# Attention with rotary embedding: another order of the rotated dimensions, key evicted ahead of exponentials, score tile of 384 first

## What was changed

- The host's weight order and tables stay; the split of the q and k weights into high and low parts, done on chip during the first feed-forward block, now writes the columns in an order in which the halves to be swapped are blocks of 32, in two instructions per piece instead of one. The biases and the cos and sin tables are loaded in 16-row pieces to match, in that block as well.
- A swap is four transfers of 32 partitions instead of eight of 16.
- The first score tile of a slot is the one of 384, the second that of 512.
- ScalarE evicts q and k of p+2 and makes the high part of k of p+1 ahead of the exponentials of the last two query tiles, and those two follow each other; the high part of q now comes ahead of the first of its copies of transposed probabilities (copy_pt 2).
- VectorE makes the low part of q ahead of the second of its two copies (copy_pt 3).

```diff
...
-    def piece(self, c):
+    def parts(self, c):
         w, at = c // 4, slice((c % 4) * self.QUARTER, (c % 4 + 1) * self.QUARTER)
-        return self.stage[w][:, at], self.g.wide[2 * w][:, at], self.g.wide[2 * w + 1][:, at]
+        src, hi, lo = self.stage[w][:, at], self.g.wide[2 * w][:, at], self.g.wide[2 * w + 1][:, at]
+        if self.NAMES[w] not in "qk":
+            return [(src, hi, lo)]
+        before = lambda ap: ap.rearrange("p (h b f i) -> p f h b i", b=2, f=2, i=16)
+        after = lambda ap: ap.rearrange("p (h f b i) -> p f h b i", b=2, f=2, i=16)
+        return [(before(src)[:, f], after(hi)[:, f], after(lo)[:, f]) for f in range(2)]
 
     def load_weight(self, sp, w):
         sp.dma_start(self.stage[w][:].rearrange("p (c n) -> p c n", c=PAIRS if self.NAMES[w] == "o" else DC),
...
@@ -775,20 +782,33 @@
 
     def load_tokens(self, sp):
         sp.dma_start(self.x[:], self.x_dram[0].rearrange("(i p) d -> p i d", p=P)).then_inc(self.x_in, 16)
-        sp.dma_start(self.bq[:], self.io["a_bq"]).then_inc(self.bias_in, 16)
-        sp.dma_start(self.g.bk[:], self.io["a_bk"]).then_inc(self.bias_in, 16)
+
+    def load_rows(self, sp, pairs, head, done):
+        for dst, src in pairs:
+            for f in range(2):
+                for b in range(2):
+                    to, at = head * ADH + f * 32 + b * 16, head * ADH + b * 32 + f * 16
+                    sp.dma_start(dst[to:to + 16], src[at:at + 16]).then_inc(done, 16)
+
+    def load_biases(self, sp, head):
+        self.load_rows(sp, ((self.bq, self.io["a_bq"]), (self.g.bk, self.io["a_bk"])), head, self.bias_in)
+
+    def load_rope(self, sp, head):
+        self.load_rows(sp, ((self.g.cos, self.io["cos"]), (self.g.sin, self.io["sin"])), head, self.rope_in)
 
     def high(self, act, step):
         for c in (2 * step, 2 * step + 1):
             act.wait_ge(self.w_in[c // 4], 16)
-            src, hi, _ = self.piece(c)
-            self.nc.scalar.copy(hi, src).then_inc(self.w_hi, 1)
+            for src, hi, _ in self.parts(c):
+                last = self.nc.scalar.copy(hi, src)
+            last.then_inc(self.w_hi, 1)
 
     def low(self, eng, ops, step, turn):
         c = 2 * step + turn
         eng.wait_ge(self.w_hi, c + 1)
-        src, hi, lo = self.piece(c)
-        ops.tensor_tensor(lo, src, hi.bitcast(F32), ALU.subtract).then_inc(self.w_lo[turn], 1)
+        for src, hi, lo in self.parts(c):
+            last = ops.tensor_tensor(lo, src, hi.bitcast(F32), ALU.subtract)
+        last.then_inc(self.w_lo[turn], 1)
 
     def statistics(self, dve):
         nc = self.nc
...
@@ -909,6 +929,10 @@
                             load_x(unit(k, i - 1 + RX))
                     if ahead and first:
                         ahead.load_weight(sp, i)
+                    if ahead and first and i >= 2:
+                        ahead.load_biases(sp, i - 2)
+                    if ahead and last and i in (1, 2):
+                        ahead.load_rope(sp, i - 1)
                     if ahead and last and i == 0:
                         for h in range(2):
                             hold(g, sp, out_s[h].sem, out_s[h].at(1, 0))
...
@@ -1161,16 +1185,16 @@
             at += WIDTH[hk[1]]
     FULL = sum(WIDTH)
     X_LOAD, X_TURN, XRES, OUT0, LEAD, AHEAD = 4, 5, 1, 4, 4, 5
-    UNITS = (((3, 0),), ((2, 0),), ((1, 0), (0, 2 * P)))
+    UNITS = (((2, 0),), ((3, 0),), ((1, 0), (0, 2 * P)))
     n = lambda x: f"att_{x}"
     c = lambda x, per, credit=0: Count(sem(n(x)), per, credit)
     one = lambda x: sem(n(x))
-    tab_in, bias_in, bo_mm, bo_s, cos_s = (one(x) for x in ("tab", "out_bias_in", "bo_mm", "bo", "cos"))
+    tab_in, rope_in, bo_mm, bo_s, cos_s = (one(x) for x in ("tab", "rope_in", "bo_mm", "bo", "cos"))
     x_in, xres_in, out_s = c("x_in", 16), c("xres_in", 16), c("out", 16, 16)
     stats_s, mom_s, veps_s, rstd_s, xn_s = c("stats", TT + 1, -1), c("moments", TT), c("veps", 1), c("rstd", 1), c("xn", TT)
     xt_mm, xhi_s, xlo_s = c("xt_mm", DC), c("xhi", DC), c("xlo", DC)
     z_mm, z_s, sin_s, sum_s, hi_s, lo_s = ([c(f"{x}_{w}", NP) for w in "qk"] for x in ("z_mm", "z", "sin", "sum", "hi", "lo"))
-    swap_s = [c(f"swap{i}", 64 * NP) for i in range(2)]
+    swap_s = [c(f"swap{i}", 32 * NP) for i in range(2)]
     s_mm, mask_s, max_s, exp_s = c("s_mm", 3 * NP), c("mask", 3 * NP), c("max", 4 * NP), c("exp", 8 * NP)
     inv_s, row_s, spread_s = c("inv", 2 * NP), c("row", 16 * NP), c("spread", 32 * NP)
     pt_mm, pta_s, ptv_s, pv_mm = c("pt_mm", 5 * NP), c("pta", 3 * NP), c("ptv", 2 * NP), c("pv_mm", NP)
...
@@ -1265,10 +1289,10 @@
         @block.sync
         def _(sp):
             tiles = lambda dram, j: dram[j].rearrange("(i p) d -> p i d", p=P)
-            for dst, src in ((cos[:], io["cos"]), (sin[:], io["sin"]), (masked[:], io["masked"]), (bo[:], io["a_bo"])):
+            for dst, src in ((masked[:], io["masked"]), (bo[:], io["a_bo"])):
                 sp.dma_start(dst, src).then_inc(tab_in, 16)
-            sp.dma_start(raw_wo, io["a_Wo"].rearrange("(c p) n -> p c n", p=P)).then_inc(bias_in, 16)
-            sp.dma_start(bvc[:], io["a_bv"][0].rearrange("(q p) -> p q", p=P), allow_slow_non_contiguous=True).then_inc(bias_in, 16)
+            sp.dma_start(raw_wo, io["a_Wo"].rearrange("(c p) n -> p c n", p=P)).then_inc(tab_in, 16)
+            sp.dma_start(bvc[:], io["a_bv"][0].rearrange("(q p) -> p q", p=P), allow_slow_non_contiguous=True).then_inc(tab_in, 16)
             for h, value in x_ready:
                 sp.wait_ge(h, value)
 
...
@@ -1276,8 +1300,7 @@
                 for part in z_s:
                     need_held(sp, part, j, u + 1)
                 for at in range(0, P, 32):
-                    for a, b in ((at, at + 16), (at + 16, at)):
-                        sp.dma_start(zs[a:a + 16, u % 2], z[b:b + 16, u % 2]).then_inc(swap_s[u % 2].sem, 16)
+                    sp.dma_start(zs[at:at + 32, u % 2], z[at ^ 32:(at ^ 32) + 32, u % 2]).then_inc(swap_s[u % 2].sem, 16)
 
             def rows(j, u):
                 need_held(sp, inv_s, j, 2 * u + 2)
...
@@ -1323,7 +1346,7 @@
             def rotate(j, u, i):
                 m = u % 2
                 if i == 1:
-                    pool.wait_ge(swap_s[m].sem, swap_s[m].at(j, 128 * (u // 2 + 1)))
+                    pool.wait_ge(swap_s[m].sem, swap_s[m].at(j, 64 * (u // 2 + 1)))
                 nc.gpsimd.tensor_tensor(z[:, m, i, :], z[:, m, i, :], cos[:], ALU.mult)
                 nc.gpsimd.tensor_tensor(zs[:, m, i, :], zs[:, m, i, :], sin[:], ALU.mult).then_inc(sin_s[i].sem, 1)
                 pool.wait_ge(sin_s[i].sem, sin_s[i].at(j, u + 1))
...
@@ -1470,12 +1493,12 @@
                     copy_pt(j, p - 1, 1)
                 if p == X_TURN and not t.last:
                     recentre(j + 1)
-                if t.has(p - 1):
-                    copy_pt(j, p - 1, 3)
                 if t.first and p == -1:
                     first_queries()
                 if t.has(p + 1):
                     query_low(j, p + 1)
+                if t.has(p - 1):
+                    copy_pt(j, p - 1, 3)
                 if p == X_LOAD and not t.last:
                     statistics(j + 1, range(TT))
                     moments(j + 1)
...
@@ -1548,26 +1572,25 @@
                 if p == X_TURN + 1 and not t.last:
                     x_high(j + 1)
                 if t.has(p):
+                    exps(j, p, 2)
                     exps(j, p, 3)
-                    exps(j, p, 2)
                 if t.has(p - 2):
                     high_part(j, p - 2)
                 if t.has(p + 2):
                     evacuate(j, p + 2, 0)
+                if t.has(p + 1):
+                    high(j, p + 1, 1)
+                if t.has(p + 2):
+                    evacuate(j, p + 2, 1)
                 if t.has(p):
                     exps(j, p, 1)
-                if t.has(p + 2):
-                    evacuate(j, p + 2, 1)
+                    exps(j, p, 0)
                 if t.has(p + 1):
-                    high(j, p + 1, 1)
-                if t.has(p):
-                    exps(j, p, 0)
+                    high(j, p + 1, 0)
                 if t.has(p - 1):
                     copy_pt(j, p - 1, 2)
                 for u in t.values()[0:1]:
                     values(j, u)
-                if t.has(p + 1):
-                    high(j, p + 1, 0)
                 if p == X_TURN and not t.last:
                     normalise(j + 1)
                 for u in t.values()[1:]:
```

More of the change, by code:

```diff
@@ L761, in __init__ @@
             one(x) for x in ("x_in", "stats", "moments", "veps", "rstd", "xn", "xt_mm", "xhi", "xlo"))
-        self.bias_in, self.bqs_s = one("bias_in"), one("bqs")
+        self.bias_in, self.rope_in, self.bqs_s = one("bias_in"), one("rope_in"), one("bqs")
         self.stage = [sb(f"a_stage_{w}", [P, 2048]) for w in self.NAMES]
@@ L800, in statistics @@
             nc.vector.bn_aggr(self.mv[:, i, :], self.stats[:, i, :]).then_inc(self.mom_s, 1)
-        dve.wait_ge(self.bias_in, 32)
```

(17 more changed lines are left out.)

## What the kernel has to compute

```python
def _rope(t):
    ...
    t1, t2 = (t[..., :D // 2], t[..., D // 2:])
    return jnp.concatenate([t1 * cos - t2 * sin, t1 * sin + t2 * cos], axis=-1)
...
q = x @ Wq + bq
kv = x @ Wkv + bkv
k, v = jnp.split(kv, [H * DQK], axis=-1)          # H = 16 heads of 64
q = _rope(q.reshape(b, s, H, DQK).transpose(0, 2, 1, 3))
k = _rope(k.reshape(b, s, H, DQK).transpose(0, 2, 1, 3))
v = v.reshape(b, s, H, DV).transpose(0, 2, 1, 3)
scores = jnp.einsum('bqhd,bkhd->bhqk', q, k) * (1.0 / np.sqrt(DQK))
scores = jnp.where(causal[None, None], scores, -jnp.inf)
probs = jax.nn.softmax(scores, axis=-1)
out = jnp.einsum('bhqk,bkhd->bqhd', probs, v)
return out.transpose(0, 2, 1, 3).reshape(b, s, H * DV) @ Wo + bo
```

## Baseline

| what | value |
|---|---|
| median of three runs | 2814.93 us (2807.67 to 2826.64) |
| profiled execution's own time | 2816.98 us, its span 2815.2 us |
| TensorE busy over the span | 2515.8 us (89%) |
| VectorE, ScalarE, GpSimd busy | 62%, 54%, 52% |
| stretch 1300 to 1600 us, inside the attention | PE 278.80, DVE 200.46, ACT 202.68, POOL 209.03 of 300 us; granted clock 0.99 |

### Its profile

How to read it: one execution, slowest core, us unless ns; L and a number is a source line. 1 busy time by engine, 2 the same in 40 slices (tenths; PEclk the granted TensorE clock), 3 DMA queues, 4 the chain that set the end, 5 groups by cost and what they waited for, 6 DMA issues and landing times. The chain is left out here.

```text
span 2815.2 us, 53216 instructions
## 1 busy us (share of the span) xinstructions
PE 2515.8 (89%) x16856; PEld 1883.7 (67%) x16856; DVE 1754.2 (62%) x3255; ACT 1526.2 (54%) x3853; POOL 1459.5 (52%) x1264
## 2 busy tenths in 40 slices
PE   7986997799999999999999998999999896986899
PEld 5752676577777777677777776777777774753576
DVE  6741676566666666666766666666676665751376
ACT  2321443566666666666666766666666662321243
POOL 1100543667666677676676766767667671100243
PEclk9998999899999999999999999999999999998999
DMA  7469543233333333333333333333333335359543
GB/s 235 163 232 382 194 149 115 56 61 81 66 73 80 63 72 65 69 81 65 70 66 73 82 63 70 80 59 81 63 72 81 62 66 192 122 196 395 194 147 107
DMA packets 252346, 326.68 MB, mean 116 GB/s; under 512 B 60704, under 2 KB 205728, under 8 KB 247968
## 3 DMA queue, kind: packets, MB, share of 16 engines
q1 hardware_dynamic: 252064, 323.24, 41.5%
HBM read 211.98 MB, written 44.04 MB: 91 GB/s over the span
## 5 line engine op out<-in xcount | busy, mean ns | idle before, releaser
L1524 ACT ACTIVATE att_prob<-att_ps_s,att_nmax 128x512 f32<-128x512 f32 (+3 forms) x1024 | 532.4, 528 | 391.2 <-DVE att_nmax L1424 377.4
L1327 POOL TENSOR_TENSOR att_z_sb<-att_z_sb,sh_vT 128x512 f32<-128x512 f32 x255 | 330.4, 1296 | 554.5 <-DMA att_zs<-att_z_sb 554.5
L1655 PE MATMUL att_ps_p<-sh_ident,att_prob 128*128 128x128 f32 x2560 | 388.9, 276 | 39.1 <-DVE att_probT L1438 18.4
L1424 DVE TENSOR_REDUCE att_nmax<-att_ps_s 128x2 f32<-128x1024 f32 (+3 forms) x512 | 410.0, 822 | 13.2
L1328 POOL TENSOR_TENSOR att_zs<-att_zs,att_sin 128x512 f32<-128x512 f32 x255 | 362.7, 1422 | 0.0
L1655 PEld LDWEIGHTS att_ps_p<-sh_ident,att_prob 128*128 128x128 f32 x2560 | 293.0, 140 | 82.8 <-ACT att_probT L1539 36.8
L1330 POOL TENSOR_TENSOR att_z_sb<-att_z_sb,att_zs 128x512 f32<-128x512 f32 x255 | 335.2, 1315 | 20.0
L1666 PE MATMUL att_ps_p<-att_probT,att_v_sb 128*64 128x512 f32 (+3 forms) x2048 | 307.7, 443 | 1.5 <-ACT att_probT L1539 1.5
L1641 PE MATMUL att_ps_s<-att_kT_hi,att_qT_hi 64*128 64x256 f32 (+2 forms) x1024 | 195.0, 376 | 107.7 <-ACT att_prob L1524 84.6
L1438 DVE COPY att_probT<-att_ps_p 128x512 f32<-128x512 f32 x256 | 175.7, 686 | 161.1 <-PE att_ps_p L1655 160.9
L1539 ACT COPY att_probT<-att_ps_p 128x512 f32<-128x512 f32 x384 | 229.7, 602 | 59.4 <-PE att_ps_p L1655 58.9
(11 more groups left out here) (199 smaller groups left out, 5553.6 us busy)
## 6 DMA issues: line engine op xcount, KB each, us to landing
att_zs<-att_z_sb SPq DMA_DIRECT2D x1024, 64.0 KB, 2.3
ffn_w<-in_e_W SPq DMA_DIRECT2D x56, 1024.0 KB, 13.6
att_R<-inverse_sums SPq DMA_DIRECT2D x256, 128.0 KB, 3.4
ffn_wg<-in_e_Wg SPq DMA_DIRECT2D x24, 1024.0 KB, 14.9
x_normalised_transposed<-dis_b_xnT SPq DMA_DIRECT2D x32, 512.0 KB, 2.9
dis_b_x<-in_x SPq DMA_DIRECT2D x16, 512.0 KB, 4.1
ex_w<-in_e_W SPq DMA_DIRECT2D x8, 1024.0 KB, 12.3
ex_wg<-in_e_Wg SPq DMA_DIRECT2D x8, 1024.0 KB, 15.8
```

The source lines that it names most:

```text
L1327: nc.gpsimd.tensor_tensor(z[:, m, i, :], z[:, m, i, :], cos[:], ALU.mult)
L1424: nc.vector.tensor_reduce(nmax[:, p % 2, qt, :], ps[:, :, at:at + (qt + 1) * P], AX.X, ALU.max, negate=True)\
L1524: nc.scalar.activation(prob[:, p % 2, hh, PLACE[qt]], ps[:, hh, at:at + (qt + 1) * P], ACT.Exp, bias=nmax[:, p % 2, qt, hh:hh + 1], accum_ ...
L1655: last = nc.tensor.transpose(turn_bank(k)[:, at:at + P], prob[:, p % 2, hh, PLACE[qt]][:, kb * P:(kb + 1) * P], g.ident[:])
```

## A guess before measuring

TensorE, busy some 93% of the attention, was taken as the bound, so only its idle time could be won: 70 to 75 us from the scores plus 10 to 15 from lesser waits, giving 2730 us, range 2695 to 2770 us.

## On the chip

Run time went down by 4.9%.

The median went from 2815.51 to 2677.82 us, a ratio of 0.951 (0.948 to 0.955): 138 us less, where 85 us less was forecast and 2695 us was the lower end of the range.

The account below looks back on a forecast made before the run.

Parts of the forecast that it names:

- lesser waits: Attention: swap issue about halved, R and division about 2.5 us earlier, giving ScalarE's chain slack; 10 to 15 us won.
- TensorE bounds the attention: Attention: TensorE busy some 93% at nearly full clock, other three engines about two thirds; only its idle time can be won.
- The term for the tile order: Attention scores: 384 first frees the buffer about 0.6 us earlier; most of TensorE's 82 us wait goes, 70 to 75 us.
- The engine orders: ScalarE's chain behind the division gets slack, so the copies that hold TensorE (13.8 us) should not get worse.
- The way to slower: ScalarE: rotated key not ready at its high part, copy_pt 2 about 1 us late, TensorE stalls each slot; about 2860 us.

## Afterwards

### Why the prediction had the direction right and the size wrong

**Main cause.** Before, the attention's slots were set by a loop of several engines and a DMA queue, and not by TensorE: key evicted, eight swap transfers issued (mostly 5.0 us, 6.3 in the slot traced), the spread of the inverse sums behind them in the same queue, division, high part, query evicted, exponentials, next key evicted. In a traced slot of 14.88 us each of these steps began when the one before it let it: the division stood idle 2.88 us for the spread sums and the high part 2.34 us for the division, and 105 of the 128 divisions waited so. Four transfers in place of eight break it: alone, with nothing else of the change but the order of dimensions that they need, they took the kernel to 2712.9 us (ratio 0.965, some 98 us); the same order of dimensions with eight transfers and the tile of 384 first stayed at 2800.59 us. That the queue's order carries the loop is shown by the kernel before with the spread merely issued ahead of the swap: 2752.09 us (0.979).

**The step that failed.** The prediction saw both facts, the 5.00 us of issue and the division's wait of 1.4 us per slot for the spread inverse sums behind it, and booked them as slack for engines that are not the bottleneck, 10 to 15 us with the lesser waits. The four transfers alone were worth 98 us. It began from "TensorE bounds the attention" because TensorE was busy 93% of it. What was missing was to follow ScalarE's order on: it evicts the next key only behind the high part that the division feeds, and that eviction is what starts the next swap. A chain of waits without slack that returns to its own start is a loop, and its length is the slot, on whichever engines it lies. TensorE's idle time, 8%, showed little of it: the largest wait, for the exponentials, stayed when the loop was broken (84.6 us before, 76.3 us with four transfers alone), while the smaller ones for the evicted query and key and for ScalarE's copies, 29.4 us together, all but went, and TensorE's busy time, which holds a part of its waiting, fell by 44 us.

**The term for the tile order.** The prediction gave 70 to 75 us to the tile of 384 first, since TensorE's wait for the exponentials over the first tile, 82 us, would mostly go. The wait did go, but that is worth its time only where TensorE sets the slot: with eight transfers and the orders of before the tile order alone gave 0.4% (2800.59 us), its wait reappearing at the evicted query and key; on top of four transfers, with the orders of before, it gave some 70 us (66 by the times, 2712.9 to 2646.5 us, 73 by the ratios). The size was right and the condition was missing: without the four transfers, which the prediction priced at little, this term would have come to some 10 us. The Trainium skill, page "Perfetto Trace Analysis", section "Optimization Strategy", advises to find the gaps of the engine under study and what blocks them, and to make that start sooner. Taken by the largest gap that rule leads to the tile order, and this case's runs do not bear it out as a first step: 0.4% for the largest gap, 3.5% for the transfers.

**The engine orders.** The prediction took the new orders as harmless: the copies that hold TensorE "should not get worse". Against the kernel before they did not, 13.9 us of waiting where it was 18.1. But with four transfers the new orders cost: with the orders of before, four transfers and the tile of 384 first, the wait is 0.2 us and the kernel takes 2646.5 us (ratio to the kernel before 0.939, against 0.951 for the whole change). The query's high part stands ahead of the copy of transposed probabilities that TensorE's transposes need; TensorE waits 0.8 us in the slot without values (18 waits for these copies, 13.9 us in all), and the ordinary slot is 12.77 and not 12.62 us. The 0.15 us of the ordinary slot are too short for a row in the waits; the timeline shows them at the same transposes, 0.10 us of later start and 0.06 us of longer run, and nowhere else in TensorE's slot. While the loop sets the slot the orders work the other way: with eight transfers and the tile of 384 first, the new orders took 2773.29 us and those of before 2800.59.

**The way to slower.** The prediction feared that something late on GpSimd would stall ScalarE, then copy_pt 2, then TensorE, and named the rotated key. In the changed kernel this does not happen. It does with eight transfers put back into it, by the rotated query: 62.6 us of waiting for ScalarE's copies, and 2773.29 us. The Trainium skill, page "TensorE: Matmul & The Clock Gate", section "Architectural detail: the array is 16× 32×32, not 1× 128×128", states that ScalarE's queue is strictly first in, first out; that kernel's trace agrees: the transposes that feed copy_pt 2 had ended at 1557.30 us, but the copy ran only at 1559.31, behind the cast that had waited 0.74 us for GpSimd.

**The sum as the runs give it,** in steps from the kernel before by their ratios: four transfers 0.965, tile of 384 first 0.939, new orders back up to 0.951; that is about -98, -73 and +34 us, together 137 of the 138 us measured. The parts do not simply add, and what each is worth depends on the order of the steps: eight transfers put back into the changed kernel cost 95 us, the tile of 512 put back cost 59 us, and the new orders win 27 us with eight transfers and lose 31 with four.

### What to carry to other kernels

A TensorE that is over 90% busy need not be what sets the time: follow one full period around all engines and queues, and if a chain in which each step waits for the one before comes back to its own start, that loop is the bound, and the largest gap of the busiest engine need not be where it shows. A period that fits is no proof; a run with one step made shorter, or taken out, is. Short transfers that need little should not stand behind long issues in a queue of program order; fewer transfers or another order of issue are both cheap to try. When several changes come together, each has to be put back alone: here one of the three took back a part of what the others had won, though with the loop unbroken it would have helped.

### What the runs showed of the hardware that was not expected

The issue of the swap's transfers goes by their number and not by their size: eight of 64 KB held the queue 5.0 us in most slots, four of 128 KB 2.5 us, some 0.63 us each, with a median landing time of 2.3 us for both. The Trainium skill, page "Perfetto Trace Analysis", section "DMA Optimizations", says that splitting transfers into smaller pieces may let the whole end sooner when the DMA engines are mostly idle; here they were busy 30% of the changed kernel's attention, and splitting its four transfers into eight cost 95 us, so this case disagrees where the issuing queue lies in a loop. About a quarter of the swaps took longer, up to 7.2 us for eight and 3.8 us for four; in the longest of them mostly one single issue took 1.4 to 2.2 us and the others 0.6. Why stays open.

Waiting also cost TensorE time that is not booked as idle: its busy time over the attention, for the same matmuls at a granted clock of 0.99, was 1678.63 us before, 1645.85 us in the changed kernel and 1634.46 us with four transfers alone. The number of booked waits does not tell it: there are 75 in the changed kernel and 152 with four transfers alone. A delay too short to be booked, like the one at the transposes of every ordinary slot of the changed kernel, counts as busy too.
